# Layer 2 of a graph network: source rows and scores gathered once and kept in memory in the edges' order

## The chip, the cores and the metric

The kernel runs on one core of one Trainium2 chip. The metric is the device time of one execution in microseconds (us); lower is better. Engines are called TensorE (PE in the profile), VectorE (DVE), ScalarE (ACT), GpSimd (POOL) and SyncE (SP). SP and GpSimd issue the DMAs here; "SPq" is SP issuing one.

## What is computed

The program is a network of four layers, each a graph stage (`gnn`) and a feed-forward stage (`ffn`), over 3125 nodes with 256 features and 53125 edges. The change lies in the graph stage of layer 2, attention over the edges with four heads of 64 features. Cut to what matters (edges include one loop per node):

```python
x_proj = (x @ lin_W.T).reshape(n, HEADS, OUT_DIM)
s_src = einsum('nhd,hd->nh', x_proj, att_src)
s_dst = einsum('nhd,hd->nh', x_proj, att_dst)
att = leaky_relu(s_src[src] + s_dst[dst] + einsum('ehd,hd->eh', e_proj, att_edge), 0.2)
exps = exp(att - segment_max(att, dst)[dst])
alpha = exps / (segment_sum(exps, dst)[dst] + 1e-12)
out = segment_sum(x_proj[src] * alpha[:, :, None], dst) + bias
```

So two things are fetched by an edge's source: the four scores `s_src[src]` and the 256 values `x_proj[src]`.

## The kernel before

The edges are sorted by destination at the start of the program and laid out in 440 tiles of 128 edges (`NT`), in groups of 8 tiles (`B`; 55 groups). `hdr` holds each edge's source and its destination within a block of 125 nodes (`P`); there are 25 blocks (`T`). `sorted_rows` holds the edges' own data in that order, `onehots` the 128x125 one-hot matrices of the destinations, one 500 KB piece per group, kept in memory by layer 1.

`gnn2` (line 2495) runs these phases one after the other; a barrier of all engines stands between two phases, and the next one starts when the last engine and the last awaited DMA of the one before are through.

- `project` (line 543) multiplies the normalised nodes with the weights, 264 columns a node: 256 values, 4 source scores, 4 destination scores. After each 5 blocks SP stores them (line 584): the values into `table` (rows of 1024 bytes) and the source scores into `tscore` (rows of 16 bytes), and waits for all stores at the end.
- `gnn2_prepare` (line 2251) is one copy.
- `gnn2_maxima` (line 2122) finds each node's maximum. SP first issues 11 loads of the edge scores `eat`, each 40 tiles of 16-byte pieces (line 2149). GpSimd gathers, tile by tile, the four source scores of 128 edges from `tscore` (line 2162) into a ring of two buffers `G`; each buffer has one semaphore, a group adds 8 x 16 to it. Before group g it waits for `s_u`, that is until VectorE has used up group g-2. VectorE adds gathered and edge scores for a whole group into `U` (line 2199), once per group, in the middle of the group before; then for every tile it makes a penalty (line 2206), ScalarE adds two heads' scores to it (line 2175), and VectorE folds four heads into `large` (lines 2216 and 2220). At the end TensorE turns `large` and VectorE reduces it.
- `gnn2_own` (line 2264) starts the sums with each node's own loop.
- `gnn2_sum` (line 2298) forms the sums. SP loads the one-hots of a group into a ring of four (line 2337). GpSimd gathers the 1024-byte rows from `table` (line 2348) into a ring of three `G`, eight gathers a group; before group g it waits until group g-3 has been weighed on both engines (`s_wa`, `s_wd`). TensorE turns the one-hots (line 2379), VectorE copies them out of PSUM (line 2424), TensorE brings each edge its destination's values with them (`bring`, line 2388, 16 passes a group), VectorE makes the scores from that and `U` (lines 2431 to 2435), ScalarE takes the exponent (line 2359). Then the rows are weighed: heads 0 and 1 on ScalarE (line 2365, 16 instructions a group), heads 2 and 3 on VectorE (line 2441, one instruction). TensorE multiplies one-hots and weighed rows (line 2400) into a ring of four PSUM banks, VectorE adds each product to `acc` (line 2452), each add after the one before it.

VectorE's order in the sums' loop is written out by hand; group g is:

```python
for g in range(NG):
    blocks = blocks_of(v, regs, blk_i, g * B)
    if g + 1 < NG: scores(g + 1)
    for t in range(B):
        add(g, t, blocks[t])
        if t in (3, 6) and g + 2 < NG: turned(g + 2, t // 4)
    if g + 1 < NG: weigh(g + 1)
```

TensorE's is `bring(g + 1)`, which waits for the second `turned` of group g+1, then the eight products of group g with the turns of group g+2 after the third and the sixth.

Of the kernel before, what the change touches and what calls it, by code (L numbers as in the profile page):

```python
# [7 lines left out]
I32 = mybir.dt.int32  # L8
# [2071 lines left out]

F2 = 264
S2 = NH * HD + NH

# [37 lines left out]

def gnn2_maxima(nc, C, hdr, blk_i, tscore, sorted_rows, eat, U, smax):

# [7 lines left out]
    with Phase(nc, "max2") as ph:  # L2131
        s_eat = ph.sems_of("eat", NT // PIECE)
        s_low, s_pen, s_u, s_msk, s_top, s_tr, s_red, s_max = (
            ph.sem(n) for n in ("low", "pen", "u", "msk", "top", "tr", "red", "max"))
        s_g = [ph.pool_dma_sem(f"g{i}") for i in range(2)]
        G = ph.ring("G", 2, [128, B * NH])
        pen = ph.ring("pen", 4, [128, P])
# [5 lines left out]
        with nc.Block() as block:  # L2143

            @block.sync
            def _(sp):
                for q in range(NT // PIECE):
                    a = q * PIECE
                    sp.dma_start(eat[:, a * NH:(a + PIECE) * NH].rearrange("p (t h) -> p t h", h=NH),
                                 rows[:, a:a + PIECE, EAT:EAT + NH]).then_inc(s_eat[q], 16)  # L2150
                for q in range(NT // PIECE):
                    sp.wait_ge(s_eat[q], 16)

            @block.gpsimd
            def _(pool):
                for g in range(NG):
                    if g >= 2:
                        pool.wait_ge(s_u, g - 1)
                    pool.nop(nofuse=True)
                    for t in range(B):  # L2160
                        k = g * B + t
                        pool.indirect_dma_start(out=G[g % 2][:, t * NH:(t + 1) * NH], out_offset=None, in_=tscore,  # L2162
                                                in_offset=bass.IndirectOffsetOnAxis(
                                                    ap=hdr[:, k * HB + SRC:k * HB + SRC + 1].bitcast(I32), axis=0)
                                                ).then_inc(s_g[g % 2], 16)

# [24 lines left out]
            def _(v):  # L2191
# [105 lines left out]

def gnn2_sum(nc, C, hdr, blk_i, table, onehots, U, sd, acc):

# [6 lines left out]
    with Phase(nc, "sum2") as ph:  # L2306
        s_oh = ph.sems_of("oh", 4)
        s_tr, s_ot, s_sp, s_ch, s_x, s_ex, s_wa, s_wd, s_mm, s_acc = (
            ph.sem(n) for n in ("tr", "ot", "sp", "ch", "x", "ex", "wa", "wd", "mm", "acc"))
        s_g = [ph.pool_dma_sem(f"g{i}") for i in range(3)]  # L2310
        OH = ph.ring("OH", 4, [128, B * P])
        OT = ph.ring("OT", 2, [P, B * 128])
        G = ph.ring("G", 3, [128, B * D])
        x = ph.ring("x", 2, [128, B * NH])
# [3 lines left out]
        def gathered(g):  # L2318
            return G[g % 3][:].rearrange("p (t h f) -> p t h f", h=NH, f=HD)

# [9 lines left out]
        with nc.Block() as block:  # L2330

            @block.sync
            def _(sp):
                for g in range(NG):
                    if g >= 4:
                        sp.wait_ge(s_mm, B * (g - 3))
                    sp.dma_start(OH[g % 4][:], onehots[g]).then_inc(s_oh[g % 4], 16)

            @block.gpsimd
            def _(pool):  # L2340
                for g in range(NG):
                    if g >= 3:
                        pool.wait_ge(s_wa, B * (g - 2))
                        pool.wait_ge(s_wd, g - 2)
                    pool.nop(nofuse=True)
                    for t in range(B):
                        k = g * B + t
                        pool.indirect_dma_start(out=G[g % 3][:, t * D:(t + 1) * D], out_offset=None, in_=table,  # L2348
                                                in_offset=bass.IndirectOffsetOnAxis(
                                                    ap=hdr[:, k * HB + SRC:k * HB + SRC + 1].bitcast(I32), axis=0)  # L2350
                                                ).then_inc(s_g[g % 3], 16)

            @block.scalar
            def _(act):
                for g in range(NG):
                    act.wait_ge(s_x, g + 1)
                    if g >= 2:
                        act.wait_ge(s_mm, B * (g - 1))
                    act.activation(weighted(g)[:, :, NH * HD:S2], x[g % 2][:].rearrange("p (t h) -> p t h", h=NH),
                                   ACT.Exp).then_inc(s_ex, 1)  # L2360
                    act.wait_ge(s_ex, g + 1)
                    act.wait_ge(s_g[g % 3], 16 * B * (g // 3 + 1))
# [53 lines left out]
            def _(v):  # L2416
# [20 lines left out]
                def weigh(g):  # L2437
                    h = NH // 2
                    v.wait_ge(s_ex, g + 1)
                    v.wait_ge(s_g[g % 3], 16 * B * (g // 3 + 1))  # L2440
                    v.tensor_tensor(weighted(g)[:, :, h * HD:NH * HD].rearrange("p t (h f) -> p t h f", f=HD),  # L2441
# [52 lines left out]

def gnn2(nc, C, hdr, blk_i, X, rstd, nbias, dr, sorted_rows, onehots, table, tscore):
    with ExitStack() as st:
# [9 lines left out]
        gnn2_maxima(nc, C, hdr, blk_i, tscore, sorted_rows, eat, U, smax)  # L2506
        gnn2_own(nc, tab, smax, sd, acc)
        gnn2_sum(nc, C, hdr, blk_i, table, onehots, U, sd, acc)
        gnn2_update(nc, acc, brow, X)
# [808 lines left out]
def program(nc, dr, out):  # L3318

    def layer(prefix):  # L3320
        return {n[len(prefix):]: a for n, a in dr.items() if n.startswith(prefix)}
# [4 lines left out]
    table = nc.dram_tensor("table", [N, D], F32).ap()  # L3326
    tscore = nc.dram_tensor("tscore", [N, NH], F32).ap()
    paths = nc.dram_tensor("paths", [NT // 8, 128, 8 * 4 * C3], F32).ap()
# [4 lines left out]
    with ExitStack() as st:  # L3333
# [8 lines left out]
        with ExitStack() as edges:  # L3342
# [8 lines left out]
            ffn1(nc, C, X, rstd, nbias, layer("L1_ffn_"), table, ybuf1)  # L3351
            gnn2(nc, C, hdr, blk_i, X, rstd, nbias, layer("L2_gnn_"), sorted_rows, onehots, table, tscore)
            ffn2(nc, C, X, rstd, nbias, layer("L2_ffn_"))
# [48 lines left out]
```

## Time and profile before

| | |
|---|---|
| median of 3 runs | 7406.46 us (7404.74 to 7411.48) |
| profiled execution | 7418.86 us, span 7417.1 us |
| busy share of the span | PE 58%, DVE 52%, POOL 46%, PEld 40%, ACT 33% |
| maxima of layer 2 (line 2162's gathers) | 4103.9 to 4689.0 us, 440 gathers |
| sums of layer 2 (line 2348's gathers) | 4749.9 to 5320.1 us, 440 gathers |
| granted TensorE clock, mean over the run | 0.766 |
| DMA, mean | 82 GB/s |

One execution on the chip is profiled; times inside it are microseconds from the start of its span. A row of a group gives the busy time and mean length of its instructions, then how long the engine idled just before them and what ended that idling ("<-"). "issue" is time in which the engine waited for nothing that the profile shows. The clock is a share of 2.4 GHz; 0.50 is the lower level of 1.2 GHz.

### The profile page before, as it was taken

The page shows a single profiled execution, that of the slowest core. Times are in us where ns is not written, and L with a number is a line of the kernel's source. Part 1 is how long each engine was busy: PE and PEld are TensorE (multiplying, and loading weights), DVE is VectorE, ACT ScalarE, POOL GpSimd, SP SyncE. Part 2 cuts the span into 40 slices and gives each one's busy share as a digit, 9 for nine tenths or more (in the row PEclk, how much of TensorE's full clock was granted, in tenths as well). Part 3 has the DMA queues.
Part 4 walks back from the last instruction along what each step waited for, and adds up shares of the span by engine and source line. Part 5 has one row for each costly group of instructions (what it writes and reads, how often), then busy time and mean ns, then how long its engine had stood idle before and what let it go on. Part 6 is the DMA issues. An engine that isn't in the chain of part 4 may idle for free. (4 is left out here: it accounts for less than half of the span.)

```text
span 7417.1 us, 77235 instructions
## 1 busy us (share of the span) xinstructions
PE 4288.0 (58%) x16520; PEld 2981.9 (40%) x16521; DVE 3885.5 (52%) x9082; ACT 2449.0 (33%) x7319; POOL 3396.3 (46%) x3234
## 2 busy tenths in 40 slices
PE   1002766293688588866994000377599956666366
PEld 1001443252444344444663000366477734454234
DVE  7123777204666666543112788766621147776752
ACT  1002555111344244422331455333333324444121
POOL 4777776102477377600113677577500008886000
PEclk8555666596899799957996555688789968888677
DMA  3104222221466455521002200255400015555000
GB/s 108 36 20 45 51 51 38 68 84 48 145 209 210 109 158 160 150 74 55 30 30 51 17 2 2 65 151 151 100 18 8 9 49 192 196 190 168 6 3 21
DMA packets 450797, 608.01 MB, mean 82 GB/s; under 512 B 263755, under 2 KB 338438, under 8 KB 436375
## 3 DMA queue, kind: packets, MB, share of 16 engines
q0 software_dynamic: 146816, 293.58, 15.3%
q1 hardware_dynamic: 303641, 310.81, 13.4%
q8 instruction: 101, 1.65, 0.1%
q14 instruction: 239, 1.96, 0.1%
HBM read 464.58 MB, written 139.39 MB: 81 GB/s over the span
## 5 line engine op out<-in xcount | busy, mean ns | idle before, releaser
L1190 POOL DMA_INDIRECT conv_G<-table,hdr x880 | 833.2, 947 | 511.4 <-POOLq L62 224.1
L2805 POOL DMA_INDIRECT sum_G<-table,hdr x440 | 600.7, 1365 | 909.0 <-POOLq L62 775.2
L1314 PE MATMUL conv_pS<-conv_G,conv_OH 128*125 128x256 f32 x1760 | 553.3, 418 | 261.9 <-issue 154.1
L1264 DVE TENSOR_TENSOR g_acc<-conv_pS,g_acc 125x256 f32 x880 | 371.8, 423 | 415.0 <-PE conv_pS L1314 410.7
L1217 ACT ACTIVATE conv_G<-conv_G,hdr 128x256 f32<-128x256 f32 x880 | 418.2, 503 | 419.0 <-DMA conv_G<-table,hdr 415.8
L2162 POOL DMA_INDIRECT max_G<-tscore,hdr x440 | 439.6, 999 | 229.3 <-issue 135.9
L823 POOL DMA_INDIRECT att_G<-table,hdr x440 | 475.1, 1080 | 144.7 <-issue 138.7
L2348 POOL DMA_INDIRECT sum_G<-table,hdr x440 | 437.5, 994 | 193.6 <-issue 133.1
L499 POOL DMA_INDIRECT sorted_rows<-front_pay,front_sl x416 | 416.4, 1001 | 209.2 <-issue 126.5
L1314 PEld LDWEIGHTS conv_pS<-conv_G,conv_OH 128*125 128x125 f32 x1760 | 293.1, 193 | 519.6 <-issue 303.3
L2834 PE MATMUL sum_pS<-sum_M,sum_OH 128*125 128x256 f32 x880 | 312.2, 440 | 287.3 <-DVE g_acc L2883 265.4
L1017 PE MATMUL att_pS<-att_Wt,att_OH 128*125 128x261 f32 x880 | 385.3, 597 | 156.6 <-DVE att_Wt L898 141.3
L2819 ACT ACTIVATE sum_PQ<-sum_PQ,hdr 128x64 f32<-128x64 f32 x1320 | 321.1, 333 | 443.6 <-DVE sum_PQ L2864 443.6
L2175 ACT ACTIVATE max_msk<-max_pen,g_U 128x125 f32<-128x125 f32 x880 | 302.8, 392 | 332.0 <-DVE max_pen L2206 323.4
L2186 PE MATMUL max_pS<-ident,max_large 128*125 128x128 f32 x100 | 17.6, 325 | 632.6 <-DVE max_large L2220 631.1
L620 PE MATMUL project_pT<-ident,project_xt 125*128 125x125 f32 x750 | 178.2, 336 | 343.5 <-DVE project_xt L662 175.9
L1017 PEld LDWEIGHTS att_pS<-att_Wt,att_OH 128*125 128x125 f32 x880 | 235.4, 289 | 272.7 <-issue 168.0
L2400 PE MATMUL sum_pS<-sum_Wt,sum_OH 128*125 128x260 f32 x880 | 294.9, 482 | 65.1 <-DVE sum_Wt L2441 64.9
L1000 PE MATMUL att_pT<-ident,att_gm 128*4 128x128 f32 x55 | 22.9, 416 | 533.0 <-DVE att_gm L866 533.0
L2365 ACT ACTIVATE sum_Wt<-sum_G,sum_Wt 128x64 f32<-128x64 f32 x880 | 216.0, 333 | 348.3 <-DMA sum_G<-table,hdr 348.3
L2834 PEld LDWEIGHTS sum_pS<-sum_M,sum_OH 128*125 128x125 f32 x880 | 177.6, 215 | 363.0 <-DVE g_acc L2883 269.9
L987 ACT ACTIVATE att_Wt<-att_M,att_Wt 128x64 f32<-128x64 f32 x1320 | 321.1, 334 | 0.1
(535 smaller groups left out, 10297.4 us busy)
## 6 DMA issues: line engine op xcount, KB each, us to landing
paths<-conv_TP SPq DMA_DIRECT2D x55, 1024.0 KB, 4.7
sum_TW<-paths SPq DMA_DIRECT2D x55, 1024.0 KB, 6.1
sum_OH<-onehots SPq DMA_DIRECT2D x110, 500.0 KB, 3.6
onehots<-conv_OH SPq DMA_DIRECT2D x55, 500.0 KB
exp_w<-in_L_ffn_w SPq DMA_DIRECT2D x16, 1024.0 KB
f_W<-in_L_ffn_W SPq DMA_DIRECT2D x16, 1024.0 KB, 9.4
conv_G<-table,hdr POOLq DMA_INDIRECT x880, 2.9
sum_G<-table,hdr POOLq DMA_INDIRECT x880, 3.7
```

Source lines behind the costliest of these rows:

```text
L499: pool.indirect_dma_start(out=sorted_rows, out_offset=bass.IndirectOffsetOnAxis(ap=sls[j][0:lanes, t:t + 1], axis=0), in_=pays[j][0:lanes, ...
L823: pool.indirect_dma_start(out=G[g % 2][:, t * F0:(t + 1) * F0], out_offset=None, in_=table, in_offset=bass.IndirectOffsetOnAxis(ap=hdr[:, ...
L987: done = act.activation(w3[:, t, h * A0:h * A0 + HD], messages(g)[:, t, 0:HD], ACT.Copy, scale=w3[:, t, h * A0 + HD:(h + 1) * A0])
L1017: pe.matmul(pS[k % RP][0:P, 0:S0], OH[g % 2][:, t * P:(t + 1) * P], weighted(g)[:, t, :], start=True, stop=True).then_inc(s_mm, 1)
L1190: pool.indirect_dma_start(out=G[u][:], out_offset=None, in_=table, in_offset=bass.IndirectOffsetOnAxis(ap=hdr[:, k * HB + SRC:k * HB + SRC ...
L1217: act.activation(G[u][:], G[u][:], ACT.Copy, scale=hdr[:, k * HB + WGT:k * HB + WGT + 1]).then_inc(s_wg, 1)
L1264: v.tensor_tensor(a, pS[k % RP][0:P, 0:D], a, ALU.add).then_inc(s_acc, 1)
L1314: pe.matmul(pS[k % RP][0:P, 0:D], OH[g % 2][:, u * P:(u + 1) * P], G[u][:], start=True, stop=True).then_inc(s_mm, 1)
L2162: pool.indirect_dma_start(out=G[g % 2][:, t * NH:(t + 1) * NH], out_offset=None, in_=tscore, in_offset=bass.IndirectOffsetOnAxis(ap=hdr[:, ...
L2348: pool.indirect_dma_start(out=G[g % 3][:, t * D:(t + 1) * D], out_offset=None, in_=table, in_offset=bass.IndirectOffsetOnAxis(ap=hdr[:, k ...
L2805: pool.indirect_dma_start(out=G[g % 3][:, t * GW:t * GW + D], out_offset=None, in_=table, in_offset=bass.IndirectOffsetOnAxis(ap=hdr[:, k ...
L2834: pe.matmul(pS[k % RP][0:P, 0:D], oh, rows(M, g, D)[:, t, :], start=True, stop=False)
```

## The change

The projection stores one table of 260 columns, `table2`: a node's 256 values and its 4 source scores, rows of 1040 bytes; the store of `tscore` is gone. The maxima gather these whole rows into a ring of three buffers. VectorE takes the scores out of columns 256 to 259. SP, behind its 11 loads, waits for each group's gathers and stores the buffer as it is into `gathered`, one contiguous piece of 128 x 8320 bytes (1.06 MB) a group. GpSimd now waits before group g until group g-3 is used (`s_u`) and stored (`s_kept`). In the sums, GpSimd does nothing; SP loads group g's piece from `gathered` behind the one-hots of the same group, once group g-3 has been weighed. The compute instructions are as before, with other strides.

```diff
-def gnn2_maxima(nc, C, hdr, blk_i, tscore, sorted_rows, eat, U, smax):
+def gnn2_maxima(nc, C, hdr, blk_i, table, gathered, sorted_rows, eat, U, smax):
...
-        s_g = [ph.pool_dma_sem(f"g{i}") for i in range(2)]
-        G = ph.ring("G", 2, [128, B * NH])
+        s_g = [ph.pool_dma_sem(f"g{i}") for i in range(3)]
+        s_kept = ph.sems_of("kept", 3)
+        G = ph.ring("G", 3, [128, B * R2])
...
+                for g in range(NG):
+                    sp.wait_ge(s_g[g % 3], 16 * B * (g // 3 + 1))
+                    sp.dma_start(gathered[g], G[g % 3][:]).then_inc(s_kept[g % 3], 16)
                 for q in range(NT // PIECE):
                     sp.wait_ge(s_eat[q], 16)
+                for i in range(3):
+                    sp.wait_ge(s_kept[i], 16 * ((NG + 2 - i) // 3))
...
-                    if g >= 2:
-                        pool.wait_ge(s_u, g - 1)
+                    if g >= 3:
+                        pool.wait_ge(s_u, g - 2)
+                        pool.wait_ge(s_kept[g % 3], 16 * (g // 3))
...
-                        pool.indirect_dma_start(out=G[g % 2][:, t * NH:(t + 1) * NH], out_offset=None, in_=tscore,
+                        pool.indirect_dma_start(out=G[g % 3][:, t * R2:(t + 1) * R2], out_offset=None, in_=table,
...
-                    v.wait_ge(s_g[g % 2], 16 * B * (g // 2 + 1))
-                    v.tensor_tensor(U[:, g * B * NH:(g + 1) * B * NH], G[g % 2][:], eat[:, g * B * NH:(g + 1) * B * NH],
+                    v.wait_ge(s_g[g % 3], 16 * B * (g // 3 + 1))
+                    v.tensor_tensor(U[:, g * B * NH:(g + 1) * B * NH].rearrange("p (t h) -> p t h", h=NH),
+                                    G[g % 3][:].rearrange("p (t w) -> p t w", w=R2)[:, :, D:R2],
+                                    eat[:, g * B * NH:(g + 1) * B * NH].rearrange("p (t h) -> p t h", h=NH),
                                     ALU.add).then_inc(s_u, 1)
...
-def gnn2_sum(nc, C, hdr, blk_i, table, onehots, U, sd, acc):
+def gnn2_sum(nc, C, hdr, blk_i, kept, onehots, U, sd, acc):
...
-        s_g = [ph.pool_dma_sem(f"g{i}") for i in range(3)]
+        s_g = ph.sems_of("g", 3)
...
-        G = ph.ring("G", 3, [128, B * D])
+        G = ph.ring("G", 3, [128, B * R2])
...
                     sp.dma_start(OH[g % 4][:], onehots[g]).then_inc(s_oh[g % 4], 16)
-
-            @block.gpsimd
-            def _(pool):
-                for g in range(NG):
                     if g >= 3:
-                        pool.wait_ge(s_wa, B * (g - 2))
-                        pool.wait_ge(s_wd, g - 2)
-                    pool.nop(nofuse=True)
-                    for t in range(B):
-                        k = g * B + t
-                        pool.indirect_dma_start(out=G[g % 3][:, t * D:(t + 1) * D], out_offset=None, in_=table,
...
+                        sp.wait_ge(s_wa, B * (g - 2))
+                        sp.wait_ge(s_wd, g - 2)
+                    sp.dma_start(G[g % 3][:], kept[g]).then_inc(s_g[g % 3], 16)
...
-        project(nc, C, X, rstd, nbias, w=W, F=F2, out=tab, store=[(table, 0), (tscore, D)],
+        project(nc, C, X, rstd, nbias, w=W, F=F2, out=tab, store=[(table, 0)],
```

`R2` is `D + NH`, 260. ScalarE's and VectorE's waits for a group's rows in the sums ask for 16 per group in place of 128.

## Rows read from the trace of the kernel before

**Rows 1.** busy time by stretch: start:end, length, each engine's busy us, PE clock, DMA share, GB/s.

```profile
4104.00:4140.00 36.00, 0.00 (x0) 0.00 (x0) 28.05 (x62) 10.98 (x34) 27.47 (x29) 0.50 1.07 27
4119.00:4715.00 596.00, 0.00 (x0) 0.00 (x0) 529.04 (x1808) 301.82 (x878) 428.18 (x428) 0.50 0.09 3
4761.50:5332.00 570.50, 436.89 (x2157) 367.20 (x2158) 345.46 (x812) 222.22 (x933) 428.62 (x431) 0.82 0.51 146
2100.00:2200.00 100.00, 80.21 (x304) 49.12 (x305) 62.67 (x180) 46.84 (x101) 75.74 (x80) 0.98 0.67 211
```

**Rows 2.** groups by line, maxima's stage: busy us, mean ns, idle before by releaser.

```profile
L2162 POOL DMA_INDIRECT max_G<-tscore,hdr x440 | 439.6, 999 | 229.3 <-issue 135.9 <-POOLq L62 82.8 <-DVE g_U L2199 10.6
...
L2199 DVE TENSOR_TENSOR g_U<-max_G,g_eat 128x32 f32<-128x32 f32 x55 | 10.4, 190 | 4.1 <-DMA max_G<-tscore,hdr 4.1
```

**Rows 3.** timeline, maxima's stage: start us, length us, engine, line, tiles.

```profile
4148.96 0.18 DVE L2199 TENSOR_TENSOR g_U<-max_G,g_eat 128x32 f32<-128x32 f32 x1
...
4408.39 0.18 DVE L2199 TENSOR_TENSOR g_U<-max_G,g_eat 128x32 f32<-128x32 f32 x1
...
4419.15 0.18 DVE L2199 TENSOR_TENSOR g_U<-max_G,g_eat 128x32 f32<-128x32 f32 x1
```

**Rows 4.** groups by line, sums' stage, same columns as group 2.

```profile
L2348 POOL DMA_INDIRECT sum_G<-table,hdr x440 | 437.5, 994 | 193.6 <-issue 133.1 <-POOLq L62 59.9 <-ACT sum_Wt L2365 0.6
L2400 PE MATMUL sum_pS<-sum_Wt,sum_OH 128*125 128x260 f32 x880 | 294.9, 482 | 65.1 <-DVE sum_Wt L2441 64.9
L2365 ACT ACTIVATE sum_Wt<-sum_G,sum_Wt 128x64 f32<-128x64 f32 x880 | 216.0, 333 | 348.3 <-DMA sum_G<-table,hdr 348.3
...
L2452 DVE TENSOR_TENSOR g_acc<-sum_pS,g_acc 125x260 f32 x440 | 187.3, 426 | 127.2 <-PE sum_pS L2400 104.1 <-DVE g_acc L2452 22.8
```

**Rows 5.** timeline of one group of eight tiles, sums' stage.

```profile
5000.30 1.95 PE L2388 MATMUL sum_pD<-g_sd,sum_OT 125*128 x16 [0.89 <-DVE sum_OT L2424]
...
5002.28 0.19 DVE L2431 TENSOR_TENSOR sum_x<-sum_pD,g_U 128x32 f32<-128x32 f32 x1
...
5003.14 0.43 DVE L2452 TENSOR_TENSOR g_acc<-sum_pS,g_acc 125x260 f32 x1
...
5007.62 0.68 DVE L2424 COPY sum_OT<-sum_pT 125x512 f32<-125x512 f32 x1
...
5008.44 1.95 PE L2388 MATMUL sum_pD<-g_sd,sum_OT 125*128 x16 [1.55 <-DVE sum_OT L2424]
...
5011.33 3.93 ACT L2365 ACTIVATE sum_Wt<-sum_G,sum_Wt 128x64 f32<-128x64 f32 x16 [6.33 <-DMA sum_G<-table,hdr]
```

**Rows 6.** timeline, first and last weighing on ScalarE, sums' stage.

```profile
4761.48 3.93 ACT L2365 ACTIVATE sum_Wt<-sum_G,sum_Wt 128x64 f32<-128x64 f32 x16 [1.13 <-DMA sum_G<-table,hdr]
...
5328.47 3.93 ACT L2365 ACTIVATE sum_Wt<-sum_G,sum_Wt 128x64 f32<-128x64 f32 x16 [9.13 <-DMA sum_G<-table,hdr]
```

**Rows 7.** timeline, end of the projection and start of the maxima, SP among them.

```profile
4092.38 2.10 SPq L584 DMA_DIRECT2D tscore<-g_tab  x1
4102.11 0.26 DVE L2260 COPY g_smax<-g_tab 125x100 f32<-125x100 f32 x1 [16.98 <-PEq L62]
4103.25 32.12 SPq L2149 DMA_DIRECT2D g_eat<-sorted_rows  x11
```

**Rows 8.** the instructions of the tensor tscore: ns min/median/max, first and last start.

```profile
L584 SPq DMA_DIRECT2D tscore<-g_tab x5: 1333/1593/2366, 4064.2 to 4092.4; - x5
```

**Rows 9.** page, part 5, layer 3's gathers; part 6, layer 1's stores, us to landing.

```profile
L2805 POOL DMA_INDIRECT sum_G<-table,hdr x440 | 600.7, 1365 | 909.0 <-POOLq L62 775.2
...
paths<-conv_TP SPq DMA_DIRECT2D x55, 1024.0 KB, 4.7
```

**Rows 10.** line 1190 from 1950 to 2400 us, layer 1's gathers.

```profile
L1190 POOL DMA_INDIRECT conv_G<-table,hdr x359: 940/946/1015, 1949.5 to 2399.5; - x180
```

**Rows 11.** DMA queues from 4790 to 5300 us: packets, MB, share of 16 engines.

```profile
q0 software_dynamic: 18864, 51.54, 34.8%
q1 hardware_dynamic: 7043, 25.04, 15.2%
```

More of the change, by code:

```diff
@@ L2081 @@
 F2 = 264
+R2 = D + NH
 S2 = NH * HD + NH
@@ L2161, in _ @@
                         k = g * B + t
-                        pool.indirect_dma_start(out=G[g % 2][:, t * NH:(t + 1) * NH], out_offset=None, in_=tscore,
+                        pool.indirect_dma_start(out=G[g % 3][:, t * R2:(t + 1) * R2], out_offset=None, in_=table,
                                                 in_offset=bass.IndirectOffsetOnAxis(
                                                     ap=hdr[:, k * HB + SRC:k * HB + SRC + 1].bitcast(I32), axis=0)
-                                                ).then_inc(s_g[g % 2], 16)
+                                                ).then_inc(s_g[g % 3], 16)
             @block.scalar
@@ L2318, in gathered @@
         def gathered(g):
-            return G[g % 3][:].rearrange("p (t h f) -> p t h f", h=NH, f=HD)
+            return G[g % 3][:].rearrange("p (t w) -> p t w", w=R2)[:, :, 0:D].rearrange("p t (h f) -> p t h f", f=HD)
         def weighted(g):
@@ L2337, in _ @@
                     sp.dma_start(OH[g % 4][:], onehots[g]).then_inc(s_oh[g % 4], 16)
-            @block.gpsimd
-            def _(pool):
-                for g in range(NG):
                     if g >= 3:
-                        pool.wait_ge(s_wa, B * (g - 2))
-                        pool.wait_ge(s_wd, g - 2)
-                    pool.nop(nofuse=True)
-                    for t in range(B):
-                        k = g * B + t
-                        pool.indirect_dma_start(out=G[g % 3][:, t * D:(t + 1) * D], out_offset=None, in_=table,
-                                                in_offset=bass.IndirectOffsetOnAxis(
-                                                    ap=hdr[:, k * HB + SRC:k * HB + SRC + 1].bitcast(I32), axis=0)
-                                                ).then_inc(s_g[g % 3], 16)
+                        sp.wait_ge(s_wa, B * (g - 2))
+                        sp.wait_ge(s_wd, g - 2)
+                    sp.dma_start(G[g % 3][:], kept[g]).then_inc(s_g[g % 3], 16)
             @block.scalar
@@ L2361, in _ @@
                     act.wait_ge(s_ex, g + 1)
-                    act.wait_ge(s_g[g % 3], 16 * B * (g // 3 + 1))
+                    act.wait_ge(s_g[g % 3], 16 * (g // 3 + 1))
                     for t in range(B):
@@ L2439, in weigh @@
                     v.wait_ge(s_ex, g + 1)
-                    v.wait_ge(s_g[g % 3], 16 * B * (g // 3 + 1))
+                    v.wait_ge(s_g[g % 3], 16 * (g // 3 + 1))
                     v.tensor_tensor(weighted(g)[:, :, h * HD:NH * HD].rearrange("p t (h f) -> p t h f", f=HD),
@@ L2492, in _, with gnn2 @@
                 ch(v.tensor_tensor(x3, x3, brow[:].unsqueeze(1).to_broadcast([P, T, D]), ALU.add))
-def gnn2(nc, C, hdr, blk_i, X, rstd, nbias, dr, sorted_rows, onehots, table, tscore):
+def gnn2(nc, C, hdr, blk_i, X, rstd, nbias, dr, sorted_rows, onehots, table, gathered):
     with ExitStack() as st:
@@ L2502, in gnn2 @@
         row_stats(nc, X, rstd, nbias, 1e-5)
-        project(nc, C, X, rstd, nbias, w=W, F=F2, out=tab, store=[(table, 0), (tscore, D)],
+        project(nc, C, X, rstd, nbias, w=W, F=F2, out=tab, store=[(table, 0)],
                 also=[(brow[:], dr["bias"].unsqueeze(0).to_broadcast([P, D]))])
         gnn2_prepare(nc, tab, smax)
-        gnn2_maxima(nc, C, hdr, blk_i, tscore, sorted_rows, eat, U, smax)
+        gnn2_maxima(nc, C, hdr, blk_i, table, gathered, sorted_rows, eat, U, smax)
         gnn2_own(nc, tab, smax, sd, acc)
-        gnn2_sum(nc, C, hdr, blk_i, table, onehots, U, sd, acc)
+        gnn2_sum(nc, C, hdr, blk_i, gathered, onehots, U, sd, acc)
         gnn2_update(nc, acc, brow, X)
@@ L3326, in program @@
     table = nc.dram_tensor("table", [N, D], F32).ap()
-    tscore = nc.dram_tensor("tscore", [N, NH], F32).ap()
+    table2 = nc.dram_tensor("table2", [N, R2], F32).ap()
+    gathered = nc.dram_tensor("gathered", [NT // 8, 128, 8 * R2], F32).ap()
     paths = nc.dram_tensor("paths", [NT // 8, 128, 8 * 4 * C3], F32).ap()
@@ L3351, in program @@
             ffn1(nc, C, X, rstd, nbias, layer("L1_ffn_"), table, ybuf1)
-            gnn2(nc, C, hdr, blk_i, X, rstd, nbias, layer("L2_gnn_"), sorted_rows, onehots, table, tscore)
+            gnn2(nc, C, hdr, blk_i, X, rstd, nbias, layer("L2_gnn_"), sorted_rows, onehots, table2, gathered)
             ffn2(nc, C, X, rstd, nbias, layer("L2_ffn_"))
```

## The prediction

> **What bounds the kernel now.** The change touches three stages of layer 2, so the page as a whole says little; I read the busy times by stretch first [rows 1]. In the maxima's stage VectorE is busy 529 of 596 us and TensorE does nothing. In the sums' stage nobody is full: TensorE 437 of 570.5, VectorE 345, ScalarE 222, GpSimd 429. An engine that issues DMAs counts as idle between them, so GpSimd's number needs the next view. Grouped by line [rows 4], each of the 440 gathers takes 994 ns in the mean and 0.30 us of issue behind it (133.1 / 440), some 1.29 us, and ScalarE waits 348.3 us for their rows and for nothing else. So the sums run at the pace at which GpSimd issues gathers. From the first to the last weighing [rows 6] that is 5328.47 - 4761.48 = 567.0 us for 54 groups of eight tiles, 10.50 us a group.
>
> The maxima are another case. There the groups by line [rows 2] show VectorE waiting only 4.1 us in all for gathers, while GpSimd waited 10.6 us for VectorE. The timeline [rows 3] gives one group per 4419.15 - 4408.39 = 10.76 us, VectorE's own pace. GpSimd needs 8 x (0.999 + 0.30) = 10.4 us for a group: it is hidden, but by 3% only. That is the cover to watch.
>
> **The change part by part.**
>
> *Projection.* Five stores of the scores fall away; SP spends 1.33 to 2.37 us on each, median 1.59 [rows 8], about 8 us in all, and the very last work of this stage is one of them (issued 4092.38, and VectorE's next stage starts at 4102.11 after 16.98 us of idling [rows 7]). The table's stores carry 1040 bytes a row for 1024, 1.6% more. The last table store can't start before the last product, so not all of the 8 us comes back. I take 5 us off; bounds 8 off, and 3 on (if rows of 1040 bytes are stored more slowly; nothing here shows any). The row shows only what the small stores cost. The Trainium skill (DMA: Bandwidth & Descriptors, "How a descriptor splits into AXI transactions") states that a descriptor that doesn't start on 256 bytes also fetches the bytes below its start; rows 1040 bytes apart mostly don't. No row here has such a pitch; an estimate by that page, some 15% more on each store, would take the 5 us nearly to 0.
>
> *Maxima, steady state.* Still 440 gathers. Their issue should cost the same: 16-byte rows take 999 ns [rows 2], 1024-byte rows 994 [rows 4] and, beside 211 GB/s of traffic, 946 at the median and 1015 at most [rows 10 and 1]. So GpSimd keeps to 10.4 us a group and VectorE to 10.76: no change. Added are 55 stores of 1.06 MB, issued by SP, which has nothing else to do. DMA engines: rows of 1 KB take 34.8% of 510 us for 51.54 MB, that is 393 gathers [rows 11], 0.348 x 510 / 393 = 0.45 us of every engine per gather; plain transfers take 0.152 x 510 us for 25.04 MB, 3.1 us per MB. A group needs 8 x 0.45 + 1.06 x 3.1 = 6.9 of 10.76 us. Fits. A store lands in about 4.7 us [rows 9]; its buffer is wanted again two groups of gathers later, some 20 us. The new wait of GpSimd on the store, behind which all later gathers stand, is therefore covered in the steady state. VectorE's addition reads 32 strided elements, a 190 ns operation [rows 2]; nothing.
>
> *Maxima, the start.* Here the cover is missing. SP first issues the 11 loads of the edge scores, 32.12 us from 4103.25 on [rows 7], and the DMA engines are full up to 4140 (share 1.07 [rows 1]). The first store stands behind these on the same queue. Until then three groups are gathered, 24 x 0.45 = 11 us of DMA time that is new, so the loads end near 4149 and the first store lands at 4149 + 4.7, say 4154. Only then may GpSimd begin group 3: 8 x 1.25 (0.946 + 0.30) = 10 us, and 3 us to landing (an estimate between the 4.7 us of a megabyte and nothing), 4167. VectorE wanted that group at 4148.96 [rows 3]. Cost 18 us, taken as 17. Lower bound: the store needn't wait for the loads to drain, only for SP (4135.4), lands at 4140, group 3 is there at 4153: 5 us. Upper: the loads are slowed twice as much, 28 us. Afterwards GpSimd's 10.4 us against 10.76 keeps up, but with no lead. The page on that point: the Trainium skill (DMA: Bandwidth & Descriptors, "Queues, rings and completion order") states that each DMA engine takes a queue's descriptors in ring order, which is the 17 us; if a later store could overtake, it would be the 5. No row shows a store behind such loads.
>
> *Sums.* The 440 gathers go; SP issues 55 loads of 1.06 MB beside the 55 of the one-hots. They are issued about two groups ahead (the buffer is free once group g-3 is weighed), some 16 us, against 4.7 us for a similar transfer [rows 9]; DMA time 1.58 MB x 3.1 = 4.9 us a group. So the rows are always there, and the next thing that is late sets the pace. The timeline [rows 5] holds one turn of that loop with no gather in it: TensorE brings the node values (from 5000.30, 1.95 us), VectorE makes the scores (5002.28), adds eight products with two copies of turned one-hots between (from 5003.14), and the second copy (5007.62 + 0.68) releases the next bringing at 5008.44. That is 8.14 us. VectorE's weighing (1.2 us) lies under the bringing, ScalarE's (3.9 us) under the adds, a group ahead. In the very next group the weighing waits for the gather instead (6.33 us on ScalarE at 5011.33), and this is what goes. I take 8.25 for 8.14, since TensorE will run some groups at the lower clock as now (mean 0.82 [rows 1]). Gain: 54 x (10.50 - 8.25) = 121.5 us; best 54 x 2.36 = 127. SP queue: the wait for the weighing stands ahead of the next one-hots, but these wait for a later event anyway (a whole group multiplied), so it costs nothing. At the start the second one-hots load behind a megabyte of rows, while the first weighing loses its wait of 1.13 us [rows 6]; I set both to nothing.
>
> *Sum.* -5 + 17 - 121.5 = -109.5 us. The profiled execution took 7418.86 us, span 7417.1, and would take 7309.4; it is 12.4 us above the median of the runs, 7406.46, so I forecast 7297.
>
> **The rivals.**
>
> *TensorE's clock stays the limit.* At the clock of now (0.82, a mix of 1.2 and 2.4 GHz) its busy time is 436.9 / 55 = 7.94 us a group [rows 1], and the bringing waits for VectorE's copy, 1.55 us in the example [rows 5]. If nothing of this overlaps, a group takes 9.5 us: the gain is 54 x 1.0 = 54 instead of 121.5, the time 7406.5 - 5 + 17 - 54 = 7364. For it: products take 482 ns in the mean [rows 4]. Against it: in layer 1, at 80% busy, the clock is 0.98 [rows 1], and here a waiting time disappears.
>
> *The maxima become bound by gathers.* The cover is 3%. In layer 3, gathers of 1 KB rows beside plain loads take 1365 ns [rows 9]; with 0.30 of issue 1.665 against VectorE's 10.76 / 8 = 1.345 a tile. If kilobyte gathers beside stores do that here, the stage grows by 440 x 0.32 = 141 us and the kernel takes 7297 + 141 = 7438, slower than before. It turns slower from 1.345 + 109.5 / 440 = 1.594 us a gather on. Against it: layer 1 gathers 1 KB rows beside stores, at 946 ns [rows 10]. A small form of it, 1.40 us a gather, adds 24: 7321, inside the range.
>
> *The loads don't free the sums,* because they come late or another wait keeps 10.5 us a group: 7406.5 - 5 + 17 = 7418, slower by 0.16%, inside the band of no change. Against it: two groups of lead and a DMA share of 0.51 now [rows 1].
>
> **How the numbers follow.** Forecast 0.76, the clock 0.12, the maxima gather-bound enough to be slower 0.04, a smaller form of it 0.06, the sums not freed 0.02. A measurement of this kernel tells about 0.2% (15 us) from no change. Faster 0.94, same 0.02, slower 0.04. The forecast's own range: best -8 + 5 - 127 = -130, 7276; worst +3 + 28 - 54 x 1.9 = -72, 7335. Down I add a few us for a faster clock in the short stages at the ends, 7268; up I reach most of the way to the clock's case, 7355.
>
> **What would show it.** Right: the maxima's groups still at 10.76 us, one gap of some 17 us in GpSimd's gathers and in VectorE near 4145 to 4167, ended by the first store; gathers near 1.0 us; in the sums no wait for rows on ScalarE, weighings 8.1 to 8.4 us apart, the clock above 0.9, GpSimd empty; the maxima's first copy about 5 us earlier. Wrong: gathers in the maxima well above 1.05 us, VectorE's additions of scores waiting for DMA in every group, or weighings 9 us apart with the clock at 0.8.

## The result and the profile after

The changed kernel takes 7310.38 us in the median of 11 runs (7281.71 to 7343.39) against 7410.06 us for the one before (7364.61 to 7433.95); the ratio is 0.988 with a 95% interval of 0.9856 to 0.9904, so 71 to 107 us are gone. The forecast was 7297 us, 109.5 less than before. The profiled execution took 7342.19 us, 76.7 less than the profiled one of before. The page, parts 1 and 2 (TensorE's clock in 40 slices of the span):

```profile
span 7340.6 us, 76891 instructions
...
PE 4238.0 (58%) x16520; PEld 2950.0 (40%) x16521; DVE 3885.5 (53%) x9082; ACT 2454.7 (33%) x7319; POOL 2958.1 (40%) x2794
...
PEclk8555666597899899956997555588799968888677
```

GpSimd is busy 438 us less and VectorE exactly as before (3885.5 us): work has left one engine. TensorE's 50 us less (4288.0 before) are the same 16520 instructions at a somewhat higher clock.

Totals of single executions scatter whatever the kernel: the lowest and the highest lie 62 us apart here and 69 us apart for the kernel before. In the twelve profiled experiments below the projection's last product lies between 4035.8 and 4091.3 us, behind code that none of them changes but for one store (run 4). So I compare three stages inside one execution, each between two instructions of VectorE that all kernels have: *projection* from the last copy of a product (line 691) to the copy that opens the maxima [rows 7]; *maxima* from there to the first copy of `gnn2_own`; *sums* from there to the reciprocal of `gnn2_update`. The stage lengths repeat to 0.7 us in the sums and 2.2 us in the maxima (the changed kernel twice, below).

| stage, us | before | after | forecast of the change | measured |
|---|---|---|---|---|
| all ahead of it | 4084.7 | 4081.6 | 0 | -3.1 |
| projection | 17.4 | 13.2 | -5 | -4.2 |
| maxima | 636.4 | 658.1 | +17 | +21.7 |
| sums | 600.0 | 508.3 | -121.5 | -91.7 |
| all behind it | 2078.6 | 2079.4 | 0 | +0.8 |

The busy times by stretch, the columns of [rows 1], for the maxima and for the sums from the first weighing to the last:

```profile
4119.00:4715.00 596.00, 0.00 (x0) 0.00 (x0) 512.50 (x1751) 291.61 (x847) 420.67 (x423) 0.50 0.66 194
4777.00:5252.00 475.00, 401.00 (x2152) 342.00 (x2152) 339.78 (x807) 226.55 (x927) 0.00 (x0) 0.88 0.52 173
```

In the maxima VectorE is busy 512.5 us in a stretch in which it was busy 529 before, and the DMA engines 0.66 in place of 0.09. In the sums GpSimd is empty, TensorE's clock is 0.88 for 0.82, and it is busy 401 of 475 us.

The sums by line, to be held against [rows 4]:

```profile
L2401 PE MATMUL sum_pS<-sum_Wt,sum_OH 128*125 128x260 f32 x880 | 266.1, 443 | 2.4 <-DVE sum_Wt L2442 2.4
L2366 ACT ACTIVATE sum_Wt<-sum_G,sum_Wt 128x64 f32<-128x64 f32 x880 | 216.0, 334 | 1.8
L2453 DVE TENSOR_TENSOR g_acc<-sum_pS,g_acc 125x260 f32 x440 | 187.7, 427 | 94.6 <-PE sum_pS L2401 64.2 <-DVE g_acc L2453 30.2
```

ScalarE's wait for rows, 348.3 us, is 1.8 us of other waits: the loads are always there. What is left in front of VectorE's adds is TensorE's product (64.2 us) and the add before (30.2). The weighings on VectorE run from 4776.51 to 5252.82, 54 distances of 8.82 us; they were 10.50.

The start of the maxima, timeline (SP's row spans several issues):

```profile
4121.51 0.19 DVE L2207 TENSOR_TENSOR g_U<-max_G,g_eat 128x32 f32<-128x32 f32 x1 [4.49 <-DMA max_G<-table,hdr]
...
4125.83 1.00 POOL L2170 DMA_INDIRECT max_G<-table,hdr  x1 [0.30 <-issue]
...
4135.57 20.14 SPq L2155 DMA_DIRECT2D gathered<-max_G  x4
...
4143.84 0.94 POOL L2170 DMA_INDIRECT max_G<-table,hdr  x1 [17.02 <-issue]
...
4155.40 0.19 DVE L2207 TENSOR_TENSOR g_U<-max_G,g_eat 128x32 f32<-128x32 f32 x1 [12.12 <-DMA max_G<-table,hdr]
```

Three groups are gathered by 4126.8. The first store is issued at 4135.57, behind the 11 loads, and GpSimd goes on at 4143.84, after 17.02 us of idling. VectorE wanted the fourth group's scores and waited 12.12 us for them, 4.49 us more for the second group's at 4121.51. The whole stage by line, to be held against [rows 2]:

```profile
L2170 POOL DMA_INDIRECT max_G<-table,hdr x440 | 437.8, 995 | 237.4 <-issue 148.5 <-POOLq L62 78.6 <-DVE g_U L2207 10.3
...
L2216 DVE TENSOR_SCALAR max_pen<-nodes,hdr 128x125 f32<-128x125 f32 x440 | 131.6, 300 | 66.2 <-DVE max_large L2230 14.6 <-issue 8.0 <-ACT max_msk L2183 3.1
...
L2207 DVE TENSOR_TENSOR g_U<-max_G,g_eat 128x32 f32<-128x32 f32 x55 | 10.3, 188 | 17.8 <-DMA max_G<-table,hdr 17.8
```

VectorE waited 17.8 us for gathers, 4.1 before: 13.7 of the 21.7 us. The gathers themselves take 995 ns (999 before), so the wide rows cost GpSimd nothing. And the penalty of line 2216 has 8.0 us of idling put down to "issue", where the same line of the kernel before had 0.2:

```profile
L2206 DVE TENSOR_SCALAR max_pen<-nodes,hdr 128x125 f32<-128x125 f32 x440 | 131.5, 299 | 58.9 <-DVE max_large L2220 14.6 <-ACT max_msk L2175 3.5 <-issue 0.2
```

The two make 21.5 of the 21.7.

### The profile page after: what moved, and what is told of

Read it like the earlier page. It is cut to its first block and busy times, and to the rows that moved or that the text cites. A ratio compares the mean times of both kernels' runs of the same rounds, so it can differ in the third digit from the quotient of the medians.

```text
span 7340.6 us, 76891 instructions
## 1 busy us (share of the span) xinstructions
PE 4238.0 (58%) x16520; PEld 2950.0 (40%) x16521; DVE 3885.5 (53%) x9082; ACT 2454.7 (33%) x7319; POOL 2958.1 (40%) x2794
## 5 line engine op out<-in xcount | busy, mean ns | idle before, releaser
L2806 POOL DMA_INDIRECT sum_G<-table,hdr x440 | 602.3, 1369 | 1458.3 <-POOLq L62 1324.6
L2170 POOL DMA_INDIRECT max_G<-table,hdr x440 | 437.8, 995 | 237.4 <-issue 148.5
L2194 PE MATMUL max_pS<-ident,max_large 128*125 128x128 f32 x100 | 17.4, 320 | 650.1 <-DVE max_large L2230 648.6
L2677 DVE SCALAR_TENSOR_TENSOR X<-exp_pY,f_gates,X 125x256 f32 x200 | 96.8, 484 | 420.8 <-PE exp_pY L2574 359.2
L2837 PE MATMUL sum_pS<-sum_PQ,sum_OH 128*125 128x256 f32 x880 | 292.8, 418 | 0.0
L620 PEld LDWEIGHTS project_pT<-ident,project_xt 125*128 125x128 f32 x750 | 115.2, 182 | 435.8 <-DVE project_xt L662 181.5
```

What stands on the lines that cost most here:

```text
L2170: pool.indirect_dma_start(out=G[g % 3][:, t * R2:(t + 1) * R2], out_offset=None, in_=table, in_offset=bass.IndirectOffsetOnAxis(ap=hdr[:, ...
L2806: pool.indirect_dma_start(out=G[g % 3][:, t * GW:t * GW + D], out_offset=None, in_=table, in_offset=bass.IndirectOffsetOnAxis(ap=hdr[:, k ...
```

## The experiments

Runs 4, 7 and 9 have one execution each, the others 4 to 10. The lengths are of the profiled execution; "group" is the mean distance of VectorE's weighings; "low" counts the groups with TensorE's clock partly at 1.2 GHz (mean below 0.985) among the 51 distances from the fourth weighing on.

| kernel | projection | maxima | sums | group | clock in the sums | low |
|---|---|---|---|---|---|---|
| before | 17.4 | 636.4 | 600.0 | 10.50 | 0.82 | 44 |
| changed | 13.2 | 658.1 | 508.3 | 8.82 | 0.88 | 29 |
| 1 changed again | 13.2 | 655.9 | 509.0 | 8.82 | 0.88 | 29 |
| 2 stores between | 13.2 | 646.4 | 508.8 | 8.83 | 0.88 | 29 |
| 3 rows twice | 13.2 | 638.2 | 599.4 | 10.48 | 0.83 | 43 |
| 4 small store back | 20.9 | 657.1 | 507.0 | 8.78 | 0.88 | 29 |
| 5 two fillers | 13.3 | 656.1 | 503.8 | 8.75 | 0.89 | 29 |
| 6 earlier turns | 13.2 | 655.4 | 468.7 | 8.09 | 0.92 | 18 |
| 7 both | 13.3 | 657.1 | 463.4 | 8.02 | 0.94 | 14 |
| 8 stores between, earlier turns | 13.2 | 645.2 | 468.4 | 8.07 | 0.92 | 17 |
| 9 four fillers | 13.2 | 656.6 | 476.1 | 8.22 | 1.00 | 1 |
| 10 as 8, turns two earlier | 13.3 | 645.1 | 485.5 | 8.38 | 0.90 | 23 |
| 11 as 8, three fillers | 13.2 | 645.3 | 453.8 | 7.83 | 1.00 | 0 |
| 12 as 8, four fillers | 13.2 | 645.4 | 478.5 | 8.25 | 1.00 | 0 |

**1, the changed kernel again.**

> The changed kernel as it is, as the base of the runs beside it. Theory: the stages repeat to 1 us: the maxima's first copy near 4094.9 us, GpSimd idle 17 us before group 3 of the maxima, weighings of the sums 8.8 us apart at a clock of 0.88, the kernel 80 to 100 us faster than before. Rival: these lengths were one execution's chance; then the stall or the distance of the weighings differs by more than 5%.

7316.57 us, ratio 0.9884 (0.9846 to 0.9921). GpSimd idles 16.6 us before group 3 (17.0 the first time). Every stage is within 2.2 us of the first time, though all ahead of them took 38 us less: the stages can be compared, the totals only roughly.

**2, stores between the loads.**

```diff
-                for q in range(NT // PIECE):
-                    (load piece q of eat)
+                piece(0)
+                piece(1)
                 for g in range(NG):
                     sp.wait_ge(s_g[g % 3], 16 * B * (g // 3 + 1))
                     sp.dma_start(gathered[g], G[g % 3][:]).then_inc(s_kept[g % 3], 16)
+                    if g + 2 < NT // PIECE:
+                        piece(g + 2)
```

> SP issues two of the 11 loads of edge scores, then store 0, then one load behind each of the first nine stores. Theory (the first store stands behind the 11 loads): GpSimd's idle time of 17 us before group 3 is gone, the addition of scores for group 3 comes some 12 us earlier, the kernel is 10 to 18 us faster than the changed one. Rival (the gathers of 1040-byte rows and their stores are slow by themselves while the loads run): the idle time moves to a later group, under 4 us gained.

The timeline of SP and of the fourth group's addition, and the lines of the stage:

```profile
4062.41 0.34 SPq L2158 DMA_DIRECT2D gathered<-max_G  x1
...
4073.69 0.34 SPq L2158 DMA_DIRECT2D gathered<-max_G  x1
...
4095.44 0.18 DVE L2212 TENSOR_TENSOR g_U<-max_G,g_eat 128x32 f32<-128x32 f32 x1
...
L2175 POOL DMA_INDIRECT max_G<-table,hdr x440 | 436.9, 993 | 228.4 <-issue 129.1 <-POOLq L62 79.9 <-DVE g_U L2212 19.1
...
L2221 DVE TENSOR_SCALAR max_pen<-nodes,hdr 128x125 f32<-128x125 f32 x440 | 130.5, 297 | 69.7 <-DVE max_large L2235 16.8 <-issue 8.5 <-ACT max_msk L2188 3.9
...
L2212 DVE TENSOR_TENSOR g_U<-max_G,g_eat 128x32 f32<-128x32 f32 x55 | 10.3, 188 | 2.4 <-DMA max_G<-table,hdr 2.3
```

The first store is out 13.4 us after the stage's opening copy at 4049.0 (40.7 us in the changed kernel), the stall before group 3 is gone, and VectorE's wait for gathers is 2.4 us in place of 17.8. The stage is 9.5 to 11.7 us shorter. The stall was the place of the stores in SP's queue, not the gathers. The idling put down to "issue" stays (8.5 us here, 4.3 in run 1). The kernel: 7295.6 us, ratio 0.986 (0.9824 to 0.9896), which by itself isn't told apart from run 1.

**3, rows twice.** The sums gather with GpSimd as before, from the table with 1040-byte rows; nothing is stored or loaded between.

```diff
-                    sp.dma_start(gathered[g], G[g % 3][:]).then_inc(s_kept[g % 3], 16)
...
-                    sp.dma_start(G[g % 3][:], kept[g]).then_inc(s_g[g % 3], 16)
+            (GpSimd: 8 gathers a group into G[g % 3][:, t * R2:(t + 1) * R2], as before)
```

> Table with rows of 1040 bytes, gathered by GpSimd in the maxima and once more in the sums, nothing kept in memory. Theory (gathers cost by their number; the stores cost the maxima their start and little more): the maxima's group is 10.8 us as before, no stall before group 3, gathers 995 ns; the sums stay bound by gathers at 10.5 us a group; kernel about 7 us faster than the one before (the projection), so 7400 against 7410. Rival (rows of 1040 bytes are slow to gather): gathers above 1.05 us or a group of the sums above 10.7 us, kernel slower than before. On the maxima: the changed kernel's groups took 10.97 us after the stall; if the stores' traffic does that, it is 10.81 here, if the wider rows or the strided addition do, it stays 10.97.

```profile
L2163 POOL DMA_INDIRECT max_G<-table,hdr x440 | 437.8, 995 | 219.0 <-issue 131.1 <-POOLq L62 78.6 <-DVE g_U L2200 9.3
...
L2209 DVE TENSOR_SCALAR max_pen<-nodes,hdr 128x125 f32<-128x125 f32 x440 | 131.5, 299 | 58.9 <-DVE max_large L2223 14.0 <-ACT max_msk L2176 4.1 <-issue 0.2
...
L2200 DVE TENSOR_TENSOR g_U<-max_G,g_eat 128x32 f32<-128x32 f32 x55 | 10.3, 187 | 5.4 <-DMA max_G<-table,hdr 5.4
```

7399.17 us, ratio 0.9984 (0.996 to 1.0008). The maxima take 638.2 us, 1.8 more than before, the gathers 995 ns, the sums' groups 10.48. So the gain lies in the sums' plain loads, and wide rows alone change nothing there. The idling put down to "issue" is back to 0.2 us: it comes with the stores, though how isn't shown. (Mean of the maxima's groups from the fifth distance on: 10.97 us in the changed kernel, 10.83 here, 10.82 before.)

**4, the small stores back,** `store=[(table, 0), (tscore, D)]`, read by nobody.

> The changed kernel with the five stores of the 16-byte score rows put back into the projection (nothing reads them). Theory: these stores are the projection's gain, so the maxima's first copy comes 7 us later again, near 4102 us. Rival: the gain came from elsewhere (another layer's variation); then the copy stays near 4095.

```profile
L584 SPq DMA_DIRECT2D table<-g_tab x5: 314/4727/5522, 4054.8 to 4080.8; - x5
...
L584 SPq DMA_DIRECT2D tscore<-g_tab x5: 1426/1866/2332, 4055.3 to 4086.5; - x5
```

The projection's tail is 20.9 us and not 13.2: these stores are the gain. It is also 3.5 us longer than before (17.4), when the same small stores stood between table rows of 1024 bytes. So the change of 4.2 us is 7.7 gained by the small stores' going and 3.5 lost to something that comes with the wide rows, in one execution of this run. In the changed kernel an issue of a table store takes SP 271 ns in the median; with the small ones between it takes 4727 ns, and 3260 before. SP's long issues come with the small stores. The absolute time missed the expectation (4096.7, not 4102), since all ahead of the stage was earlier; the length is what answers.

**5, two fillers on TensorE,** in `bring`, ahead of its wait:

```diff
+                    for f in range(2):
+                        pe.matmul(pD[g % 2][:, 256:512], C["ident"][:], C["row"][:, 0:256], start=True, stop=True)
                     pe.wait_ge(s_ot, 2 * g + 2)
```

> The changed kernel with two more products a group on TensorE, into unused columns of a PSUM bank and read by nobody, where TensorE waits for VectorE's second copy of turned one-hots (1.3 to 1.7 us a group). Nothing else changes. Theory (the sums' groups take 8.8 us and not 8.14 because TensorE's clock falls to 1.2 GHz behind its idle times): the clock rises from 0.88 to above 0.95 and the weighings come 8.2 to 8.4 us apart, the sums' stage 20 to 35 us shorter, although TensorE does more. Rival (TensorE's work or VectorE's chain sets 8.8 us whatever the clock): 8.8 to 9.4 us, same or slower.

7339.45 us, ratio 0.9899 (0.9841 to 0.9957). Clock 0.89, groups 8.75, 29 low ones as without. The distance is close to the rival's, but the clock that the theory asks for never came, so the run decides for neither. What it did show is in its single groups. In the changed kernel 22 take 8.22 us in the mean at the full clock (most 8.15, none above 8.52), and 29 take 9.18 with a stretch at 1.2 GHz (8.98 to 9.50, but for one of 8.22); here it is much the same. The loop of 8.14 us that the prediction had read was right to 0.01 us. The question became what brings the stretches on.

**6, earlier turns.**

```diff
-                        if t in (2, 5) and g + 2 < NG:
+                        if t in (1, 4) and g + 2 < NG:
                             turn(g + 2, t // 3)
...
-                        if t in (3, 6) and g + 2 < NG:
-                            turned(g + 2, t // 4)
+                        if t in (2, 5) and g + 2 < NG:
+                            turned(g + 2, t // 3)
```

> The changed kernel with the turns of group g+2 one product earlier on TensorE (after the second and fifth) and VectorE's copies one add earlier. Theory (the loop copy, bringing, scores, adds sets the pace): the copy that releases the bringing comes 0.64 us earlier, and TensorE idles less before it; the weighings come 8.3 to 8.6 us apart, clock above 0.90. Rival (VectorE's own work or the loads of rows set the pace): unchanged at 8.8.

7259.78 us, ratio 0.981 (0.9764 to 0.9855). The sums lose 40 us, more than expected. Groups at the full clock take 7.57 us, about 8.15 less one add (0.43 + 0.21): the loop copy, bringing, scores, adds is what sets the pace. And there are 18 low groups in place of 29.

**7, earlier turns and two fillers.**

> Both of the two before. Theory: with the clock near full, VectorE's own work is next: scores 0.86, eight adds with two copies 5.7, weighing 1.3, together 7.9 to 8.1 us a group. Rival (TensorE's added work now stands in the way): 8.3 us or more.

The busy times by stretch from the first weighing to the last:

```profile
4784.00:5216.00 432.00, 426.18 (x2364) 359.91 (x2363) 339.64 (x807) 226.99 (x930) 0.00 (x0) 0.94 0.57 193
```

Groups at 8.02 us, clock 0.94, 14 low. The mean is in the expected 7.9 to 8.1 by chance only: groups at the full clock take 7.57 as in run 6, so VectorE's own work isn't what sets it. And TensorE is busy 426 of 432 us by the profile, with hardly any idle time left, yet 14 groups are low.

**8, both repairs** (edits of 2 and 6).

> Stores between the loads of edge scores, and the earlier turns. Theory: the two gains lie in different stages and add up: the maxima's stage 646 us as with the stores between, the sums as with the earlier turns alone, kernel 25 to 40 us faster than the changed one. Rival: one of them was paid elsewhere; under 15 us.

7281.62 us, ratio 0.9848 (0.9801 to 0.9895). By stages they add up as expected: maxima 645.2, sums 468.4. The total doesn't show it; against run 6 it is even higher, within the scatter of what lies ahead.

**9, four fillers,** the edit of 5 with `range(4)`.

> As the filler run, with four added products a group in place of two, about 2 us of work at the full clock, more than TensorE's wait for the copy (0.9 to 1.7 us). The runs so far: groups at the full clock take 8.15 us, those with a stretch at 1.2 GHz some 1.0 us more; such a stretch is in 29 of 51 groups of the changed kernel, in 29 with two fillers and in 18 with the earlier turns. Theory A (idle time of TensorE brings the stretches on): with no idle left they vanish, clock above 0.97, all groups at 8.4 to 8.7 us. Theory B (the idle time isn't what brings them on): still in a third or more of the groups, clock 0.94 or less, mean group above 9.0 us.

The busy times by stretch from the first weighing to the last:

```profile
4741.00:5184.00 443.00, 440.22 (x2577) 377.51 (x2575) 339.99 (x808) 227.05 (x929) 0.00 (x0) 1.00 0.56 186
```

The clock does what theory A says. TensorE is busy 440 of 443 us, the clock is 1.00, one group of 51 has a stretch at 1.2 GHz, and a group takes 8.15 us, less than the 8.4 to 8.7 expected. That idle time is the whole reason doesn't follow, since run 7 had almost none and kept 14 low groups. TensorE does about 1 us more work a group than in run 5, and the stage is 27.7 us shorter than there, 33 us shorter than without any.

**10, turns two earlier** (after the first and fourth product, copies after the second and fifth add; with the stores between).

> Stores between the loads, and the turns two products earlier than in the changed kernel (after the first and fourth), VectorE's copies after the second and fifth add. If the loop copy, bringing, scores, adds still sets the pace, groups at the full clock take 0.64 us less than with one earlier (7.57), 6.9 to 7.0 us. If TensorE's own work is next (16 product passes, 8 turning and 16 bringing passes, 7.1 us at the full clock) or VectorE's, they stay at 7.2 to 7.6, and the sums' stage gains under 15 us.

7303.33 us, ratio 0.9875 (0.9829 to 0.992). Groups at the full clock take 7.80 us in the mean, outside both expectations and longer than in run 6, and 23 are low; the sums take 17 us more than in run 8. The waits of TensorE's products, run 6 and then this one, both from 4800 to 5100 us:

```profile
PE sum_pS L2401 <- DVE sum_Wt L2442: 0.4, 1, 0.4
...
PE sum_pS L2406 <- DVE sum_Wt L2447: 26.4, 36, 1.1
```

The columns are us in total, times and longest. TensorE now waits for VectorE's weighing, which stands behind all adds in VectorE's order, some 0.7 us in every group: the bringing is ready earlier, and the weighing isn't.

**11 and 12, both repairs with three and with four fillers.**

> Stores between the loads, the turns one product earlier, and three added products a group on TensorE. From the runs so far: TensorE's idle time brings the stretches at 1.2 GHz on, and a group at the full clock with the earlier turns takes 7.57 us. Theory: with about 1.5 us of added work there is no idle left; nearly all groups at 7.6 us, clock above 0.97, the sums' stage 440 to 452 us against 468 with the turns alone; kernel 50 to 70 us faster than the changed one. Rival: the added work no longer fits into a group of 7.57 us, groups take 8.0 us or more and the stage stays at 460 or above.

> The same with four added products. If three leave idle time, this one has the higher clock and is faster; if three are enough, it is slower by the added product, about 0.25 to 0.5 us a group, the sums' stage at 455 to 475 us.

The sums of run 11, from the first weighing to the last:

```profile
4724.00:5146.00 422.00, 416.61 (x2471) 360.62 (x2470) 339.79 (x807) 227.21 (x931) 0.00 (x0) 1.00 0.59 197
```

Run 11: 7238.62 us, ratio 0.9792 (0.9764 to 0.982); run 12: 7252.48, ratio 0.9812 (0.9778 to 0.9846). With three, no group is low; most take 7.80 us, 0.23 more than the loop needs, with TensorE busy 416.6 of 422 us. That is the share of run 7 (426.18 of 432), where 14 groups were low. With four they take 8.23, as expected slower by about one product, though the stage of 478.5 us is past the expected 475. The sums' stage of run 11 (453.8) missed the expected 440 to 452 by 2 us. It is the fastest kernel of the study, some 70 us below the changed one by the medians and 67 by the two stages (658.1 + 508.3 against 645.3 + 453.8), 14.6 of these from work whose result nobody reads (468.4 to 453.8).

## Why the prediction was right, and where its sizes were off

*Projection.* Forecast 5 us less, measured 4.2 (17.4 to 13.2); run 4 shows the cause, and that it is a difference: 7.7 us gained by the small stores, near the bound of 8, and 3.5 lost beside wide rows (read with the small stores in place), past the 3 of the other bound. The rows themselves are stored nearly as fast: a packet of 1040 bytes took 54 ns in the changed kernel, one of 1024 bytes 52 before. So the 15% estimated for each store isn't there.

*Maxima, steady state.* "No change" held for the gathers: 995 ns, VectorE bound, the three per cent of cover enough (GpSimd waited 10.3 us for VectorE, 10.6 before). The 10.76 us were one group's; the mean was 10.82 before and is 10.97 now. The DMA engines' share was put at 6.9 of 10.76 us a group, 0.64; the stage shows 0.66. What the step left out is 4 to 8 us of "issue" in VectorE, five gaps of 1.2 to 1.9 us after 4170 us, only in kernels with the stores (changed 8.0, run 1 4.3, run 2 8.5; before and run 3 0.2). "+0" there should have been +4 to +8. Its mechanism wasn't tried.

*Maxima, the start.* Forecast 17 us, measured 13.7, of which 12.1 are the wait before the fourth group. The place, the releaser and the order were as said: GpSimd idle 17.02 us before group 3 until a store behind the loads had landed. The forecast let GpSimd go on 51 us behind the stage's first load (4103.25 to 4154); it was 48 (4096.01 to 4143.84), since the loads were slowed less than assumed: their last packet ended 43.4 us behind the first issue, against 46 forecast. Run 2 moved the stores and the stall went. The Trainium skill (DMA: Bandwidth & Descriptors, "Queues, rings and completion order") has a ring's descriptors taken in order. The trace agrees: the store was issued at 4135.57, its first packet began at 4139.23, and the last packet of the loads ended at 4139.43.

*Sums.* This is the term that was mis-sized: 121.5 us forecast, 91.7 measured. The step "I take 8.25 for 8.14, since TensorE will run some groups at the lower clock" failed in its number, not in its kind. The loop of 8.14 us was exact (8.15), and the low groups aren't a few but 29 of 51, each about 1.0 us longer: 22 x 8.22 + 29 x 9.18 over 51 gives 8.77, and with the slow first groups 8.82. The rival with the clock as the limit priced 9.5 us a group; the truth lay between the two, a little nearer to the forecast. That cost 54 x (8.82 - 8.25) = 31 us. Two of the signs named for being right, weighings 8.1 to 8.4 us apart and a clock above 0.9, didn't come (8.82 and 0.88). The argument against that rival, layer 1's clock of 0.98 at 80% busy [rows 1], didn't carry over: here TensorE is busy 84% of the time at 0.88. The timeline of before had the price to be read, in the stretch of [rows 5]:

```profile
5002.24 1.58 PE L2400 MATMUL sum_pS<-sum_Wt,sum_OH 128*125 128x260 f32 x6
...
5012.62 2.96 PE L2400 MATMUL sum_pS<-sum_Wt,sum_OH 128*125 128x260 f32 x6 [2.23 <-DVE sum_Wt L2441]
```

Six passes took 1.58 us in the one group and 2.96 in the next. Counting such groups, and not taking 0.1 us for them all, was the step to make.

*The sum.* The three terms gave -109.5, and the stages -74.2 in one pair of executions; the ratio's interval is -71 to -107. The forecast change lies just outside it. That the median of 7310.38 us came within 13.4 us of the forecast of 7297, while the stages miss theirs by 35, is partly luck: the code around them scatters by more than that. The other rivals fell: 1 KB rows beside stores didn't stretch the gathers (run 3 and the changed kernel both 995 ns), and the loads freed the sums.

**TensorE's clock.** Shown: groups at the full clock take 8.15 us with and without fillers; four added products a group take the low groups from 29 to 1 and bring 33 us (run 9); two bring 5 and leave 29 (run 5), though they halve TensorE's idle time (1.72 to 0.81 us in a group at the full clock); shortening the loop brings the low groups to 18. Not shown: what brings a stretch at 1.2 GHz on. The idle time that the profile shows isn't enough to say it, as runs 7 and 11 have the same busy share and 14 and 0 low groups. Nor does a single wait tell. TensorE waited 0.88 and 1.34 us for VectorE's copy in neighbouring groups of the changed kernel, of which one was slow afterwards and the other not:

```profile
5008.28 2.01 PE L2389 MATMUL sum_pD<-g_sd,sum_OT 125*128 x16 [1.34 <-DVE sum_OT L2425]
...
5011.72 1.06 PE L2380 MATMUL sum_pT<-ident,sum_OH 128*125 128x128 f32 x4
5012.57 2.57 PE L2401 MATMUL sum_pS<-sum_Wt,sum_OH 128*125 128x260 f32 x6
5014.98 0.60 PE L2380 MATMUL sum_pT<-ident,sum_OH 128*125 128x128 f32 x4
...
5017.33 1.95 PE L2389 MATMUL sum_pD<-g_sd,sum_OT 125*128 x16 [0.88 <-DVE sum_OT L2425]
...
5020.53 0.60 PE L2380 MATMUL sum_pT<-ident,sum_OH 128*125 128x128 f32 x4
```

The same four turning passes take 1.06 us at 5011.72 and 0.60 at 5014.98 and 5020.53: the first are at 1.2 GHz, the others at 2.4.

## What to carry to other kernels

Fetching by index once and keeping the result in order paid here, where the second use was bound by the issue of gathers, even though 58 MB were written and then read in its place: beside VectorE, which was busy anyway, the stores cost 4 to 8 us and the stall at the start. And the new bound can be read beforehand from one turn of the loop that the old wait didn't touch. Look at what stands ahead of a new store in its queue, above all many small loads at the start of a stage: there a ring that was deep enough in the steady state isn't. And price the next bound at TensorE's clock as it will be, group by group and not in the mean; if TensorE waits in every turn, shorten the wait or fill it, and count the low groups afterwards: two added products changed little, three or four did it.

## What the runs showed of the hardware

- Work added to an engine with idle time made the kernel faster. Four products a group that nobody reads took the sums' stage from 509.0 to 476.1 us, with TensorE's clock at 2.4 GHz in place of a mean of 0.88.
- Wide rows cost the DMA engines somewhat more than their bytes, and the last gathers of a stage much more. The software queue of the changed kernel from 4170 to 4650 us and from 4680 to 4710 us, then of run 3's sums from 4790 to 5220 us:

```profile
q0 software_dynamic: 17589, 48.77, 36.1%
...
q0 software_dynamic: 607, 1.66, 62.5%
...
q0 software_dynamic: 15934, 44.21, 37.1%
```

  At 0.1331 MB a gather that is 0.361 x 480 us for 366 gathers, 0.473 us of every engine for one, and 0.480 in run 3, against 0.452 in [rows 11]: 5 to 6% more for 1.6% more bytes. The Trainium skill (DMA: Bandwidth & Descriptors, "How a descriptor splits into AXI transactions") has unaligned descriptors fetch more than they carry; the direction agrees, the size is well below the 15% that the prediction took from it as an estimate. In the last 30 us of the gathers one takes 1.5 us of every engine, with rows of 1024 bytes before as well; why wasn't tried. It stayed hidden.
- Under the stores' traffic VectorE has gaps of 1.0 to 2.0 us, three to six in the stage, that end with no event the profile shows; in the two kernels without the stores there are none once the stage runs. That engines' instructions arrive later beside such traffic would fit; it wasn't tried.
- SP's time on an issue depends on what stands before it: 271 ns for a table store with nothing small before it, 4727 ns with the 16-byte rows before it; 0.44 us for a load of edge scores behind a store (run 2), 3.6 us in the mean for the 11 in a row (39.52 us). That the queue was backed up would fit; it wasn't tried.
